# Macaron block on one core: tokens routed in two halves, the second between the first half's expert tiles, and 16-bit router logits

### What does this kernel compute?

```python
B, T, D, E, H, K = 4, 1024, 256, 8, 512, 2          # 4096 tokens, 8 experts, 2 chosen

def ffn(x, router_w, w1, w2):
    logits = jnp.einsum('btd,ed->bte', x, router_w)
    top_vals, top_idx = jax.lax.top_k(logits, K)
    top_w = softmax(top_vals)
    h = jnp.square(relu(jnp.einsum('nd,edh->enh', xf, w1)))
    y = jnp.einsum('enh,ehd->end', h, w2)
    return sum over the two chosen of top_w * y[chosen]

x = x + 0.5 * ffn(layernorm(x), router_w, w1, w2)
x = x + mamba_block(layernorm(x))       # d_inner 512, d_state 16, 64 heads, a scan over 1024 steps
x = x + 0.5 * ffn(layernorm(x), router_w, w1, w2)
```

### What was edited?

`HT` chunks, half of the 32, are routed, tabled and tiled by themselves, into a `disp` of their own. The bound on tiles is now 39 for a half (`TILES` is (2*16*128 + 8*127)/128), so 78 a phase for 71. Routing became a generator with labels, and `until(routing, label)` advances it between tiles as PE_AT, DVE_AT, ACT_AT and POOL_AT say; the first five groups of each phase still go before the first tile. In the second phase the 16 chunks of the first half are loaded, summed and stored beside the second half's tiles; the other 16 stay behind the last tile. The router's product takes the rows' fp16 high and low halves and fp16 halves of the router's weights, so that the transposes move fp16. The weight splits go with the first four groups. The square `hq` of every second tile moves from DVE to ACT, the tile indices are computed four tiles at a time, and routing has send buffers for four groups in place of two. Many buffers moved to a second arena, `lake`.

```diff
-NS = 2 * NT + E
+HT = NT // 2
+CAP = HT * P + P
+TILES = (2 * HT * P + E * (P - 1)) // P
+NS = 48
...
+        def until(routing, label):
+
+            for at in routing:
+                if at == label:
+                    return
+
...
-                cc.link(dve.tensor_copy(lg[:, :], banks[2 + g % 2][:, 0:GT_ * E]))
+                cc.link(dve.tensor_reduce(lg[:, :].rearrange("p (j e) -> p j e", e=E),
+                                          logit_ps.rearrange("p (j two e) -> p j e two", two=2, e=E), AX.X, ALU.add))
                 for j in range(GT_):
...
+
+            start_count()
             stats(0)
             stats(1)
-            yield
+            yield ("stats", 1)
             if r:
                 dve.wait_ge(S("m_intra"), NT)
             norm(0)
+            low(0)
             for g in range(NG):
                 if g + 2 < NG:
                     stats(g + 2)
+                    yield ("stats", g + 2)
                 if g + 1 < NG:
                     norm(g + 1)
+                    yield ("norm", g + 1)
                 choose(g)
-                low(g)
-                if r == 0:
-                    for k in range(g * 4, g * 4 + 4):
-                        split_low(dve, k)
+                yield ("choose", g)
+                if g + 1 < NG:
+                    low(g + 1)
+                    yield ("low", g + 1)
                 place_rows(g)
-                if g == 0:
-                    yield
                 if g:
                     weights_of(g - 1)
+                yield ("place", g)
+                if r == 0 and g < HG:
+                    for k in range(g * 8, g * 8 + 8):
+                        split_low(dve, k)
+                if g % HG == HG - 1:
+                    yield from table(g // HG)
...
-
+                act.activation(ed[g % 2][:, :], dm[g % 2][:, :], ACT.Exp, scale=1.0 / WSCALE).then_inc(S("ed"), 1)
+
+            rows(0)
             turned_rows(0)
-            rows(0)
             for g in range(NG):
                 if g + 1 < NG:
-                    turned_rows(g + 1)
+                    rows(g + 1)
+                    yield ("rows", g + 1)
                 ratio(g)
-                if g == 0:
-                    yield
-                if r == 0:
-                    for k in range(g * 4, g * 4 + 4):
+                yield ("ratio", g)
+                if r == 0 and g < HG:
+                    for k in range(g * 8, g * 8 + 4):
                         split_high(act, k)
                 if g + 1 < NG:
-                    rows(g + 1)
+                    turned_rows(g + 1)
+                if r == 0 and g < HG:
+                    for k in range(g * 8 + 4, g * 8 + 8):
+                        split_high(act, k)
+                yield ("turned", g + 1)
...
             def turned_rows(g):
                 for h in range(2):
                     q = 2 * g0 + pair(g, h)
-                    pe.wait_ge(S("xh"), q + 1)
+                    pe.wait_ge(S("lo"), q + 1)
                     if q >= 2:
                         pe.wait_ge(S("xt"), q - 1)
-                    for c in range(2 * KD):
-                        m = pe.transpose(banks[h][:, c * P:(c + 1) * P], xh[q % 4][:, c * P:(c + 1) * P], ident)
+                    to = banks[h][:, :].bitcast(F16)
+                    for x in range(2):
+                        for c in range(2 * KD):
+                            at = (2 * h + x) * ROW + c * P
+                            m = pe.transpose(to[:, (x * 2 * KD + c) * P:(x * 2 * KD + c + 1) * P],
+                                             drow[g % HG][:, at:at + P], ident16)
                     m.then_inc(S("xt_ps"), 1)
 
...
             def logits(g):
                 for h in range(2):
                     q = 2 * g0 + pair(g, h)
                     pe.wait_ge(S("xt"), q + 1)
-                    if g0 + g >= 2:
-                        pe.wait_ge(S("ohb"), g0 + g - 1)
+                    if g0 + g:
+                        pe.wait_ge(S("ohb"), g0 + g)
                     for x in range(2):
-                        for c in range(KD):
-                            m = pe.matmul(banks[2 + g % 2][:, (2 * h + x) * E:(2 * h + x + 1) * E],
-                                          xT[h][:, (x * KD + c) * P:(x * KD + c + 1) * P], rw[:, c * E:(c + 1) * E],
-                                          start=c == 0, stop=c == KD - 1)
+                        j = 2 * h + x
+                        for c in range(2 * KD):
+                            m = pe.matmul(logit_ps[:, j * 2 * E:(j + 1) * 2 * E],
+                                          xT[h][:, (x * 2 * KD + c) * P:(x * 2 * KD + c + 1) * P],
+                                          rwf[:, c % KD * 2 * E:(c % KD + 1) * 2 * E], start=c == 0, stop=c == 2 * KD - 1)
                     m.then_inc(S("logit_ps"), 1)
 
...
                 m.then_inc(S("rank_ps"), 1)
 
             turned_rows(0)
             logits(0)
             for g in range(NG):
+                ranks(g)
+                yield ("ranks", g)
+                if g == 0 and r:
+                    pe.wait_ge(S("m_GT"), NT)
+                    pe.wait_ge(S("m_x"), NT)
                 if g + 1 < NG:
                     turned_rows(g + 1)
-                ranks(g)
-                if g == 0:
-                    if r:
-                        pe.wait_ge(S("xt"), 2 * g0 + pair(1, 1) + 1)
-                    yield
-                    if r:
-                        pe.wait_ge(S("m_GT"), NT)
-                        pe.wait_ge(S("m_x"), NT)
-                if g + 1 < NG:
+                    yield ("turned", g + 1)
                     logits(g + 1)
+                    yield ("logits", g + 1)
...
+                for i in range(2 * GT_):
+                    j = i // 2
+                    pool.indirect_dma_start(disp[g // HG], bass.IndirectOffsetOnAxis(ap=sloti[g % HG][:, i:i + 1], axis=0),
+                                            drow[g % HG][:, j * ROW:(j + 1) * ROW], None).then_inc(S(f"scat_{g % HG}"), 16)
+                    yield ("sent", g, i)
...
-        def experts_store(pool, r):
...
+
+        POOL_AT = {t: ("sent", 5 + (t - 3) // (2 * GT_), (t - 3) % (2 * GT_)) for t in range(3, 3 + 3 * 2 * GT_)}
+
+        def experts_store(pool, r, routing):
+            until(routing, ("sent", HG, 2 * GT_ - 1))
+            until(routing, ("power", NG - 1))
+            for s in range(2 * TILES):
+                q, t, n = 2 * r + s // TILES, s % TILES, 2 * r * TILES + s
+                pool.wait_ge(S("didx"), q * NTAKES + t // NTAKE + 1)
+                pool.wait_ge(S("ysb"), n + 1)
...
                 pool.indirect_dma_start(ychosen, bass.IndirectOffsetOnAxis(ap=didx[:, t % NIDX:t % NIDX + 1], axis=0),
-                                        ysb[t % YB][:, :], None).then_inc(S(f"yst_{t % YB}"), 16)
-
...
-            pe.wait_ge(S("stage_used"), 4 * NCHUNK)
+                                        ysb[n % YB][:, :], None).then_inc(S(f"yst_{n % YB}"), 16)
+                if s in POOL_AT:
+                    until(routing, POOL_AT[s])
+
+        PE_AT = {0: ("turned", 5), 2: ("logits", 5), 5: ("ranks", 5), 6: ("turned", 6), 8: ("logits", 6), 12: ("ranks", 6),
+                 13: ("turned", 7), 15: ("logits", 7), 19: ("ranks", 7)}
+
+        def experts_pe(pe, r, routing):
+            until(routing, ("ranks", HG))
...
+            for s in range(2 * TILES + 3):
+                if s < 2 * TILES:
+                    expert(s)
+                if 1 <= s <= 2 * TILES:
+                    up(s - 1)
+                if s >= 3:
+                    down(s - 3)
+                if s - 1 in PE_AT:
+                    until(routing, PE_AT[s - 1])
...
+        ACT_AT = {0: ("turned", 5), 2: ("rows", 6), 4: ("ratio", 5), 6: ("turned", 6), 9: ("rows", 7), 11: ("ratio", 6),
+                  13: ("turned", 7), 18: ("ratio", 7)}
+        PADS_AT = 24
+
+        def experts_act(act, r, routing):
+            until(routing, ("ratio", HG - 1))
+            until(routing, ("turned", HG))
+            pads(act, 2 * r, range(1, E, 2))
+            until(routing, ("ratio", HG))
...
-                    act.wait_ge(S("hh"), n - 1)
-                act.activation(hr[t % 2][:, :], banks[2 + t % 2][:, :], ACT.Relu, scale=1.0 / WSCALE).then_inc(S("hr"), 1)
+                if n >= 2 and n % 2 == 0:
+                    act.wait_ge(S("hq"), n // 2)
+                act.activation(hr[n % 2][:, :], up_ps(n)[:, :], ACT.Relu, scale=1.0 / WSCALE).then_inc(S("hr"), 1)
                 act.wait_ge(S("hr"), n + 1)
                 if n >= HB:
                     act.wait_ge(S("down"), n - HB + 1)
-                act.activation(hh[t % HB][:, :], hr[t % 2][:, :], ACT.Square).then_inc(S("hh"), 1)
-
-            def yout(t):
...
+            for s in range(2 * TILES + 2):
+                if s < 2 * TILES:
+                    relu(s)
+                if s >= 2:
+                    yout(s - 2)
+                if s in ACT_AT:
```

(136 more changed lines are left out.)

462 lines of the change are left out of this document (228 added, 234 removed).

### What did one profiled run look like?

How to read it: one execution, slowest core, us unless ns; L and a number is a source line. 1 busy time by engine, 2 the same in 40 slices (tenths; PEclk the granted TensorE clock), 3 DMA queues, 4 the chain that set the end, 5 groups by cost and what they waited for, 6 DMA issues and landing times.

```text
span 1223.3 us, 40055 instructions
## 1 busy us (share of the span) xinstructions
PE 954.1 (78%) x14296; PEld 817.6 (67%) x14296; DVE 918.1 (75%) x2881; ACT 712.3 (58%) x1708; POOL 525.4 (43%) x591
## 2 busy tenths in 40 slices
PE   3452599999738999899999899999765279999960
PEld 3441599899736777777777677777554169899860
DVE  4986466666629999899999999999877646666658
ACT  1342355565437888788887888878422135566530
POOL 2787233333323444344444444443277723333330
PEclk9999999999959999999999999999855589999985
DMA  9546444544344666566566566655422434444449
GB/s 237 180 158 218 96 104 97 97 99 100 80 104 88 119 123 122 106 117 118 112 123 121 108 118 123 123 105 95 73 76 95 135 80 98 97 102 102 97 122 356
DMA packets 193058, 147.50 MB, mean 121 GB/s; under 512 B 112545, under 2 KB 160673, under 8 KB 192737
## 3 DMA queue, kind: packets, MB, share of 16 engines
q0 software_dynamic: 40992, 70.23, 27.3%
q1 hardware_dynamic: 146112, 69.45, 24.2%
q10 hardware_dynamic: 5760, 5.26, 1.4%
HBM read 41.34 MB, written 51.35 MB: 76 GB/s over the span
## 4 chain that ended last, share of the span: by engine, by line
DVE 29%; SPq 20%; PE 15%; issue 15%; POOL 9%; DMA 8%; ACT 3%; DVEq 0%; POOLq 0%; ACTq 0%
SPq L636 11%; POOL disp L582 7%; DVE cv L903 6%; SPq L638 4%; PE bank L700 4%; PE bank L686 4%; DVE arena L964 3%; PE bank L1293 2%; SPq L619 2%; DVE q_ L882 2%; DVE th L909 2%; DMA arena<-disp 2%; ACT th L1173 2%; DVE yc L943 2%; PE bank L1362 1%
## 5 line engine op out<-in xcount | busy, mean ns | idle before, releaser
L686 PE MATMUL bank<-arena,weights 128*128 128x128 f16 x3408 | 216.5, 221 | 62.2 <-DMA arena<-disp 61.5
L645 POOL DMA_INDIRECT ychosen<-arena,didx x142 | 138.1, 973 | 271.0 <-DVE didx L751 248.2
L686 PEld LDWEIGHTS bank<-arena,weights 128*128 x3408 | 203.6, 99 | 69.3 <-issue 66.3
L759 DVE TENSOR_TENSOR arena<-arena 128x512 f32<-128x512 f32 x142 | 98.2, 692 | 156.2 <-ACT arena L721 155.4
L700 PE MATMUL bank<-weights,arena 128*128 x1704 | 208.6, 273 | 0.0
L721 ACT ACTIVATE arena<-bank 128x512 f32<-128x512 f32 x142 | 84.8, 597 | 191.5 <-PE bank L686 175.9
L700 PEld LDWEIGHTS bank<-weights,arena 128*128 128x128 f16 x1704 | 160.9, 98 | 16.2
L582 POOL DMA_INDIRECT disp<-arena,sloti x128 | 133.9, 1046 | 52.8 <-issue 35.3
L903 DVE SCALAR_TENSOR_TENSOR cv<-U,vec,cv 128x128 f32<-128x128 f32 x480 | 128.8, 346 | 0.0
L1049 POOL DMA_DIRECT2D yi<-turned_y x32 | 27.7, 866 | 189.9 <-DMA turned_y<-y 189.9
L764 DVE TENSOR_TENSOR arena<-arena 128x512 f16<-128x512 f32 x142 | 98.2, 692 | 4.8
(11 more groups left out here) (171 smaller groups left out, 2098.0 us busy)
## 6 DMA issues: line engine op xcount, KB each, us to landing
arena<-in_w SPq DMA_DIRECT2D x16, 512.0 KB, 4.9
yg<-ychosen SPq DMA_DIRECT2D x32, 256.0 KB, 2.8
X<-yg POOLq DMA_DIRECT2D x64, 128.0 KB, 3.6
arena<-dtx SPq DMA_DIRECT2D x128, 64.0 KB, 3.2
yi<-yc POOLq DMA_DIRECT2D x32, 256.0 KB, 3.9
turned_y<-y SPq DMA_DIRECT2D x128, 64.0 KB, 1.8
yi<-turned_y POOLq DMA_DIRECT2D x32, 256.0 KB, 4.1
arena<-ychosen SPq DMA_DIRECT2D x32, 256.0 KB, 6.0
```

What stands on the lines that cost most here:

```text
L645: pool.indirect_dma_start(ychosen, bass.IndirectOffsetOnAxis(ap=didx[:, t % NIDX:t % NIDX + 1], axis=0), ysb[t % YB][:, :], None).then_inc ...
L686: mm = pe.matmul(o, chunk(where, 2 * ("hl".index(w) * WN + c * HID + m * P), P), v, start=c == 0 and n_ == 0, stop=c == KD - 1 and n_ == 2)
L759: dve.tensor_tensor(hq[t % 2][:, :], hr[t % 2][:, :], hr[t % 2][:, :], ALU.mult).then_inc(S("hq"), 1)
```

### How fast was the old version?

| what | value |
|---|---|
| median of 3 runs | 1222.21 us (1220.07 to 1228.23) |
| span of the profiled execution | 1223.3 us |
| PE busy | 954.1 us (78%) |
| DVE busy | 918.1 us (75%) |
| ACT busy | 712.3 us (58%) |
| POOL busy | 525.4 us (43%) |
| first and last write of `didx`, one for each of 142 tiles | 138.2 and 1180.8 us |

### What happened to the run time?

Change in run time: -2.3%.

The changed kernel takes 1195.74 us (median of 4 runs, 1193.8 to 1196.57), against 1223.74 us for the kernel before on the same chip. The ratio is 0.9771, 95% interval 0.9751 to 0.979. The forecast was 1195 us.

The account below looks back on a forecast made before the run. The prediction took the kernel as bound stage by stage: routing by group steps, experts by PE, the end by loads and sums. Savings of 95 us less 68 us added gave 1222 - 27 = 1195 us, range 1168 to 1219 us.

Parts of the forecast that it names:

- 44 and 30 us: Before each phase's first tile: 46 us saved in the second and 32 in the first, less 2 us each for ranking a fifth group.
- The step of 11.6 us a group: Second phase's routing: POOL's eight indirect sends set the pace; four groups off the path save 4 x 11.6 = 46 us.
- The first phase: First routing, 12.9 us a group: four groups make 52 us, taken as 32 for added weight splits and ring refills.
- Seven more tiles a phase: Expert stages: padding of two halves makes 78 tiles for 71, 7 x 2.7 = 19 us a phase, 38 us added.
- "The expert stage is PE's", with SyncE keeping up only just,: Expert stage: PE sets 2.66 to 2.78 us a tile; SyncE's transposing loads only just keep up.
- Hidden work on PE: Between tiles: three groups' transposes, logits and ranks, 46 small matmuls each, add 8 us a phase, 16 us.
- The sums beside the tiles: Second phase's tiles: the first half's loads and sums between tiles load SyncE, 5 us added.
- The end: Behind the last tile: 34 us of loads and sums at DMA share 0.96 shrink by half, 17 us saved.
- Waits of the in-order engines: Where in-order engines meet the routing's chain: waits add 5 us.
- 16-bit logits: Hidden groups on PE: counted only as added work, within the 8 us a phase with transposes and ranks.
- The strongest way to the other side: Tiles: inserted routing steps stop PE, 8 us for each of six hidden groups, +48 us, 1243 us; slower by over 1%: 0.07.
- The three savings: Savings of 46 us (second routing), 32 us (first routing) and 17 us (last sums), together 95 us before added costs.

### Why was the prediction right?

The sum was right, and each stretch has its sign. Several terms were mis-sized in opposite directions, and one statement about the bound was wrong in part.

- **What the outcome rests on.** The main cause is that eight of the sixteen groups of routing no longer stand ahead of a first tile: three of each phase are hidden between tiles, and one more of each has sends that the first tile no longer waits for. In the second phase the first tile waits for POOL's 32nd send, which starts 45.0 us behind the first one; before, it waited for the 64th, 89.3 us behind it. The stretch from the first phase's last tile to the second phase's first lost 42.8 us, and the first phase's first product came at 106.1 us for 133.1. The forecast was 44 and 30 us. With all routing put back ahead of the tiles, and all else kept, the kernel took 1237.1 us and was slower than before (ratio 1.0149 for 0.9771), so hiding is worth 41 us by the medians and 46 us by the ratios.
- **The step of 11.6 us a group** (eight sends at POOL's pace) was right for the second phase: 4 x 11.6 = 46 us forecast, 43 us measured with the fifth group's ranking in it. The sends' pace was the same before and after, 64 in 89.3 and in 89.0 us with all routing ahead of the tiles. That POOL sets this pace is read from the trace, where DVE is as busy; no run changed POOL's work alone.
- **The first phase** was forecast to keep only 32 of its 52 us, because the weight splits move into four groups and three stages must refill. The size was nearly right, the reason only in part. One chunk waited 15.2 us in a queue behind the second half of x; loading x after the sixth chunk brought the first product from 106.1 to 96.2 us and the kernel to 1186.0 us. Six stages on top of that took the refills away and brought it to 88.8 us. In the changed kernel the first tile also waited 5.6 us for padding rows to land, which the forecast did not have.
- **Seven more tiles a phase** at 2.7 us were forecast at 38 us for both phases. With three tiles fewer in each half the expert stages were 14.8 and 14.9 us shorter, 2.5 us a tile, so the seven cost 17 us a phase. A stage of 78 tiles with nothing hidden was 18.6 us longer than the stage of 71 before, so it is 35 to 37 us in all.
- **"The expert stage is PE's", with SyncE keeping up only just,** was the wrong way round for the kernel before, by a small margin. There 70 more reads of a table word on SyncE, with nothing else changed, made the kernel 35 us slower (ratio 1.0285), 31 us of it in the expert stages. A tile took 2.72 to 2.75 us, while PE's own chain of a tile is 1.34 + 1.31 = 2.65 us. In the changed kernel the bound moves within a stage. From 990 to 1070 us, behind the hidden groups and ahead of the sums, the chain is PE's alone (L773 and L786 are the products with w1 and w2):

```profile
by line: PE bank L773 49.9%; PE bank L786 49.1%; issue 0.7%; PE bank L605 0.2%; PE bank L608 0.1%; PE bank L606 0.1%
```

- **Hidden work on PE** was too dear in the sum: 138 small matmuls a phase at 8 us, 16 us in all. With all routing ahead of the tiles the expert stages were only 2.7 and 3.0 us shorter: 5.7 us, or 0.02 us a matmul. Why they are so cheap stays open. A slack of PE beside SyncE, 0.07 to 0.1 us a tile or 5 to 8 us over 78 tiles, would be of the right size, but PE's waits in the first phase's tiles do not show it: 5.9 us with the hidden work and 5.8 us without.
- **The sums beside the tiles** were too cheap: 5 us forecast for sixteen more loads on SyncE. With all sums at the end, the second expert stage was 9.9 us shorter and the end 13.8 us longer, so the split of the sums gives about 4 us, no more than the noise. The same loads issued by ACT made that stage 7.3 us shorter and brought the kernel to 1187.7 us. Moving only DVE's sums, where the waits were seen, brought nothing (1195.1 us).
- **The end** was forecast to lose 17 us, half of the 34 us of loads and sums, and lost 13.9.
- **Waits of the in-order engines** were put at 5 us. No run gives them alone. Of the 54.6 us by which the two tile stages grew, 2 to 4 us are left over when the tiles, the hidden work and the sums are taken off.
- **16-bit logits** brought little: with fp32 transposes and products again the kernel took 1198.9 us, some 4 us more and within the intervals. They had no term of their own as a gain in the forecast. The move of half of the squares to ACT brought nothing (ratio 0.9774 without it).
- **The strongest way to the other side** (hidden steps that stop PE through other engines, +48 us) did not come about. In the first phase's tiles PE waited 5.9 us in all for anything other than its own work, against 6.3 us behind the first tile in the kernel before. In the second phase's it waited 11.3 us for DVE, 10.0 of it from 1078 to 1140 us, where the sums lie and the hidden groups are done.

So the closeness of 1195 to 1195.7 us is partly luck. The three savings came out 7 us smaller than forecast (83.7 for 91) and the sums beside the tiles 5 us dearer; the hidden work, 10 us cheaper, and the tiles, 1 to 3 us cheaper, made up for it.

One thing looked open: the second routing without hiding took 69.8 us for 93.2 before, though 16-bit products by themselves gave about 4 us at most. The trace settles it. Before, the first product came 5.9 us behind the start of the last send; without hiding it came 17.3 us ahead of it, since its tile needs only the first half's sends. That is 23.2 of the 23.4 us, and the 64 sends took as long as before. So neither the products nor the four send buffers have a part in it. In the first phase the same order brought only 4.4 us (128.7 for 133.1 us), for the weight loads and splits stand there in the first half's groups.

### What carries over to other kernels?

Work hidden beside a stage costs what its fullest queue has to give for it, and a DMA queue's issue counts as such a queue: here 276 small matmuls were nearly free (5.7 us for six groups), while sums beside the tiles cost 10 us, 7 of them through sixteen loads on SyncE. Before adding loads to a stream of loads, add up the issue time of one step (here 1.21 + 0.43 us for two DMAs, and the rest of 2.7 us for reads, registers and gaps) and compare it with the step; if they are equal, issue from another engine. When loads are reordered, look for the one small load that everybody waits for and keep the large, late-needed ones behind it. And when a stage waits for the last of many sends, ask first whether it needs them all: with the sends no faster, a first tile that needs only half of them starts that much earlier.

### What did the runs show of the hardware that I had not expected?

- Register work on SyncE counts in full: 70 reads of one word from SBUF, with rows of 0.28 and 0.18 us, made the expert stages 31 us longer, 0.44 us each, and the kernel 35 us slower.
- The DMA engines had room where I had suspected them: with the sums' loads on ACT, PE kept 260 and 250 matmuls in 20 us at a DMA share of 0.85 and 0.81, for 201 and 187 at 0.68 and 0.70 with the loads on SyncE.
- The busy time of a matmul differs by the stretch that it stands in more than I had thought. In the first routing of the kernel before, from 40 to 120 us, 96 fp32 router products kept PE busy for 21.4 us, 0.22 us each; in the tiles' stream, at the same granted clock of 1.00 (2.4 GHz), 32 of them had 3.7 us of busy time, 0.12 us each. What makes the difference no run shows.
